# Routing four groups of tokens inside the second low-rank layer, and reordering the shared loop

## What was changed

The second low-rank layer takes over the norm, the gate, the choice, the ranking and the placing of groups 0 to 3, and GpSimd sends groups 0 to 2 there. The shared loop of the first mixture stage takes the tiles of groups 4 to 7 first, routing only these, and then those of groups 0 to 3. In both mixture stages one group is late instead of two; the second weights are loaded inside the shared block; the wait for the early rows moves to ScalarE in the next block, into which the tables of slots move too; and TensorE loads expert numbers every 4 tiles instead of every 12. The layer's own weights are loaded again ahead of it, in one block with the norm and the mixture's small tables, and its loops (those of the first low-rank layer too) are unrolled.

```diff
-LATE_GROUPS = 2
+LATE_GROUPS = 1
+ROUTED_FIRST, SENT_FIRST = 4, 3
 # lora_ffn, VectorE: loops unrolled, and for the second layer (ahead is set)
+                    if leads(n - 5):
+                        routing.choose(dve, n - 5)
 ...
-                        norm.statistics(x4, h)
+                        last = norm.statistics(x4, h)
+                        if ahead:
+                            last.then_inc(stats_ready, 1)
+                        if leads(h):
+                            dve.wait_ge(stats_ready, h + 1)
+                            norm.of_tiles(runs, GT * h, GT, run_work[:, 0:GT], run_bits[:, 0:GT])
+                            for t in range(GT * h, GT * (h + 1)):
+                                norm.apply_tile(X, dispatch.rows(h)[:, t % GT, 0:DIM], t).then_inc(rows_ready, 1)
+                    if leads(n - 5):
+                        dve.wait_ge(lora_made, min(n, GROUPS))
+                        routing.place(dve, n - 5, rank_cols)
+                if ahead:
+                    dve.wait_ge(stats_ready, GROUPS)
+                    norm.of_tiles(runs, GT * ROUTED_FIRST, TILES - GT * ROUTED_FIRST, run_work[:, :], run_bits[:, :])
 # GpSimd
+                    dispatch.send(pool, range(SENT_FIRST))
 # TensorE
+                        if leads(g - 5):
+                            routing.rank(pe, g - 5, rank_cols)
 ...
+                            if leads(g - 4):
+                                if j:
+                                    tile_logits(GT * (g - 4) + j - 1)
+                                turn_tile(GT * (g - 4) + j)
 # shared_and_dispatch
+    order = list(range(GT * routed, TILES)) + list(range(GT * routed))
+    late_routed = GROUPS - routed
 # SyncE, after the pieces of w13
+                    sp.dma_start(w2_lo[rows, k, :, :].bitcast(F32), of[rows_of, :, :]).then_inc(second_loaded, 16)
+                sp.wait_ge(second_loaded, 16 * 3)
 # GpSimd
-                dispatch.send(pool, range(GROUPS - LATE_GROUPS))
-                dispatch.wait_sent(pool, GROUPS - LATE_GROUPS)
+                dispatch.send(pool, range(sent, GROUPS - LATE_GROUPS))
 # split_second_and_pad: the loads of w2 are gone from it
             def _(act):
+                dispatch.wait_early_sent(act)
+                for e in range(EXPERTS):
                     nc.scalar.copy(w2[0][:, :, e, :], w2[1][:, :, e, :].bitcast(F32)).then_inc(hi_ready, 1)
 ...
 # VectorE: the tables of slots, from the shared block
             def _(dve):
+                end = Chain(dve, sem(name + "_end_links"), 64)
 ...
-            dispatch.wait_sent(pool, GROUPS)
+                dispatch.wait_late_sent(pool)
 # expert_tiles, TensorE
-                    if p == 0:
-                        from_tile = max(i - 4, 0) if isinstance(i, int) else i - 4
-                        number = min(i + long_turn, count) - from_tile if isinstance(i, int) else long_turn + 4
+                    if p % GT == 0:
+                        from_tile = max(i - GT, 0) if isinstance(i, int) else i - GT
+                        number = min(i + GT, count) - from_tile if isinstance(i, int) else 2 * GT
 # macaron_kernel
-                norm.finish(sem, "ffn2")
-                lora_ffn(nc, "ffn2", sem, X, norm, w_lora, w_dense, w_b[:, :], ident[:, :], iota8)
 ...
-            moe(nc, sem, "moe1", X, norm, ident[:, :], inp, (x_slots, y_dram), shares)
+            moe(nc, sem, "moe1", X, norm, ident[:, :], inp, (x_slots, y_dram), shares, follows_lora=True)
 ...
-            moe(nc, sem, "moe2", X, norm, ident[:, :], inp, (x_slots, y_dram), shares)
+            moe(nc, sem, "moe2", X, norm, ident[:, :], inp, (x_slots, y_dram), shares, follows_lora=False)
```

More of the change, by code:

```diff
@@ L120, in _, with of_tiles @@
                 self.finish_on_scalar(act)
[L122 to L127, removed]
+    def of_tiles(self, chain, first, n, work, bits):
+        vec = self.nc.vector
+        s = self.stats[:, bass.ds(first, n), :]
+        mean, var, rstd = (a[:, bass.ds(first, n)] for a in (self.mean, self.var, self.rstd))
         vec.tensor_tensor(mean, s[:, :, 1], s[:, :, 4], ALU.add)
@@ L159, with lora_ffn @@
 LA = LER + LORA_E
-def lora_ffn(nc, name, sem, X, norm, w_lora, w_dense, w_b, ident, iota8):
+def lora_ffn(nc, name, sem, X, norm, weights, ident, space=None, ahead=None):
+    w_lora, w_dense, w_b, iota8 = weights
     with ExitStack() as mem:
         def sb(n, shape, dt=F32):
+            if space:
+                return space(shape, dt)
             return mem.enter_context(nc.sbuf_tensor(f"{name}_{n}", shape, dt))
@@ L183, in lora_ffn, with leads, rank_cols, logits @@
         dense_made, out_made, added = sem(name + "_dense_made"), sem(name + "_out_made"), sem(name + "_added")
+        if ahead:
+            routing, dispatch, gate_w = ahead
+            tile_T = [sb(f"tile_T{p}", [P, KD, P]) for p in range(2)]
+            run_work, run_bits = sb("run_work", [P, TILES // 2]), sb("run_bits", [P, TILES // 2], I32)
+            ps_tile = ps("ps_tile", [P, 512])
+            stats_ready, run_links, rows_ready, tile_turned, tile_ready = (
+                sem(f"{name}_{n}") for n in ("stats_ready", "run_links", "rows_ready", "tile_turned", "tile_ready"))
+        def leads(g):
+            return ahead and 0 <= g < ROUTED_FIRST
+        def rank_cols(a, b):
+            return ps_lora[:, 1, 2 * LA + a:2 * LA + b]
+        def logits(a, b):
+            return ps_tile[:, DIM + a * EXPERTS:DIM + b * EXPERTS]
         def lora_cols(j, a, b):
@@ L192, in _, with normalize @@
                 rstd_col = norm.rstd[:, 0:1]
-                def turn(u, p):
-                    n = 2 * u + p
+                def normalize(n):
+                    if n >= 2:
+                        dve.wait_ge(xT_made, n - 1)
+                    norm.apply(X[:, GT * n:GT * (n + 1), :], xn[:, n % 2], n).then_inc(xn_ready, 1)
+                if ahead:
+                    runs = Chain(dve, run_links, Norm.RUN_LINKS * (ROUTED_FIRST + 1))
+                    runs.item(0)
+                    routing.begin(dve)
+                normalize(0)
+                for n in range(GROUPS + 3):
+                    if live(n + 1, GROUPS):
+                        normalize(n + 1)
                     if live(n - 2, GROUPS):
@@ L239, in turn, with _ @@
                         dve.wait_ge(added, h + 1)
-                        norm.statistics(x4, h)
-                steps(dve, GROUPS, turn, tail=3, head=2)
+                        last = norm.statistics(x4, h)
+                        if ahead:
+                            last.then_inc(stats_ready, 1)
[7 more added lines that the diff above has]
+                        routing.place(dve, n - 5, rank_cols)
+                if ahead:
+                    dve.wait_ge(stats_ready, GROUPS)
+                    norm.of_tiles(runs, GT * ROUTED_FIRST, TILES - GT * ROUTED_FIRST, run_work[:, :], run_bits[:, :])
+            if ahead:
+                @block.gpsimd
+                def _(pool):
+                    dispatch.send(pool, range(SENT_FIRST))
             @block.scalar
             def _(act):
-                def step(u, p):
-                    g = 2 * u + p
+                for g in range(GROUPS + 2):
                     if live(g - 2, GROUPS):
@@ L252, in step @@
                         nc.scalar.copy(twT[:, :], ps_twT[:, :]).then_inc(twT_ready, 1)
+                    if leads(g - 4):
+                        for t in range(GT * (g - 4), GT * (g - 3)):
+                            if t >= 2:
+                                act.wait_ge(routing.logits_ready, t - 1)
+                            act.wait_ge(tile_turned, t + 1)
+                            nc.scalar.copy(tile_T[t % 2][:, :, :], pairs_of_rows(ps_tile[:, 0:DIM])).then_inc(tile_ready, 1)
                     if live(g - 1, GROUPS):
@@ L259, in step, with turn_tile, tile_logits @@
                         act.wait_ge(xT_made, g + 1)
-                        nc.scalar.copy(xT[:, p], ps_xT[:, :, :]).then_inc(xT_ready, 1)
-                steps(act, GROUPS, step, tail=2, head=2)
+                        nc.scalar.copy(xT[:, g % 2], ps_xT[:, :, :]).then_inc(xT_ready, 1)
+                    if leads(g - 4):
+                        routing.score(act, g - 4, logits(0, GT).rearrange("p (t e) -> p t e", t=GT))
             @block.tensor
             def _(pe):
-                def step(u, p):
-                    g = 2 * u + p
+                def turn_tile(t):
+                    pe.wait_ge(rows_ready, t + 1)
+                    if t % GT == 0 and t:
+                        pe.wait_ge(routing.scores_ready, t // GT)
+                    for k in range(KD):
+                        last = nc.tensor.transpose(ps_tile[:, k * P:(k + 1) * P],
+                                                   dispatch.rows(t // GT)[:, t % GT, k * P:(k + 1) * P], ident)
+                    last.then_inc(tile_turned, 1)
+                def tile_logits(t):
+                    pe.wait_ge(tile_ready, t + 1)
```

(179 more changed lines are left out.)

246 lines of the change are left out of this document (128 added, 118 removed).

## What the kernel has to compute

```python
x = x + 0.5 * low_rank_ffn(layernorm(x))      # dense + top-2 of 8 low-rank experts
x = x + attention(layernorm(x))
x = x + 0.5 * low_rank_ffn(layernorm(x))      # the second low-rank layer
x = x + 0.5 * moe(layernorm(x))               # first mixture stage
x = x + memory_layer(layernorm(x))            # an exponential smear along the sequence
x = x + 0.5 * moe(layernorm(x))               # second mixture stage

def moe(x):                                   # 16 routed experts, top 4, and a shared one
    scores = sigmoid(x @ gate_w.T) + gate_b
    weights, indices = top_k(scores, 4)
    weights = weights / weights.sum(-1)
    shared = silu(x @ w1s) * (x @ w3s) @ w2s
    routed = sum_k weights[k] * (silu((x @ w1[e]) * (x @ w3[e])) @ w2[e])   # e = indices[k]
    return shared + routed
```

## The kernel as it stood

| | us |
|---|---|
| median of 3 runs (1973.93 to 1974.38) | 1974.21 |
| the profiled execution | 1974.22 |
| its span | 1972.4 |
| PE busy | 1429.6 (72%) |
| DVE busy | 1338.9 (68%) |
| ACT busy | 831.3 (42%) |
| POOL busy | 782.3 (40%) |

### Its profile

How to read it: one execution, slowest core, us unless ns; L and a number is a source line. 1 busy time by engine, 2 the same in 40 slices (tenths; PEclk the granted TensorE clock), 3 DMA queues, 4 the chain that set the end, 5 groups by cost and what they waited for, 6 DMA issues and landing times. The chain is left out here.

```text
span 1972.4 us, 38968 instructions
## 1 busy us (share of the span) xinstructions
PE 1429.6 (72%) x9504; PEld 1114.3 (56%) x9505; DVE 1338.9 (68%) x3681; ACT 831.3 (42%) x2114; POOL 782.3 (40%) x951
## 2 busy tenths in 40 slices
PE   3979999998797830299999907797840199999900
PEld 3968333335695620299999903355630199999900
DVE  5854677775585871288888868975880288888867
ACT  1134666664123621266666602123630266666600
POOL 0000443443000776444444465400776444444443
PEclk9989899999798975599999957998985599999955
DMA  3028344440002534644444352201533644444356
GB/s 119 1 86 266 116 97 94 95 94 7 0 1 60 162 128 143 212 128 123 126 125 123 107 199 86 86 0 57 160 129 132 223 126 124 123 127 125 107 203 233
DMA packets 170787, 229.47 MB, mean 116 GB/s; under 512 B 66294, under 2 KB 123990, under 8 KB 170070
## 3 DMA queue, kind: packets, MB, share of 16 engines
q1 hardware_dynamic: 139142, 149.90, 27.4%
q0 software_dynamic: 26112, 73.44, 10.2%
q10 hardware_dynamic: 5456, 5.25, 0.8%
HBM read 134.10 MB, written 103.28 MB: 120 GB/s over the span
## 5 line engine op out<-in xcount | busy, mean ns | idle before, releaser
L835 POOL DMA_INDIRECT x_slots<-moe_early_rows,moe_slot_i x192 | 200.2, 1043 | 293.4 <-DVE moe_slot_i L986 236.1
L1284 PE MATMUL moe_routed_ps_x<-ident,moe_late_rows 128*128 128x128 f32 x576 | 112.6, 277 | 242.6 <-DMA moe_late_rows<-x_slots 220.4
L1197 POOL DMA_INDIRECT y_rows<-moe_late_rows,work x192 | 186.0, 969 | 257.6 <-DVE moe_late_rows L1262 250.5
L606 DVE TENSOR_SCALAR at_w<-at_s 128x1024 f32<-128x1024 f32 x144 | 174.9, 1222 | 66.0 <-PE at_s L625 65.4
L1294 PE MATMUL moe_routed_ps_h<-moe_w_hi,moe_routed_xT_hi 128*128 x576 | 212.3, 369 | 0.3
L1284 PEld LDWEIGHTS moe_routed_ps_x<-ident,moe_late_rows 128*128 128x128 f32 x576 | 69.8, 141 | 248.1 <-DMA moe_late_rows<-x_slots 221.4
L576 ACT ACTIVATE at_w<-at_s,threshold 128x1024 f32<-128x1024 f32 x144 | 160.7, 1117 | 88.1 <-PE at_s L625 88.1
L1315 PE MATMUL moe_routed_ps_y<-moe_w_hi,moe_routed_hT_hi 112*128 x576 | 186.6, 324 | 1.2 <-DVE moe_routed_hT_hi L1255 1.2
L1294 PE MATMUL moe_routed_ps_h<-moe_w_lo,moe_routed_xT_hi 128*128 x576 | 187.3, 325 | 0.0
L1294 PE MATMUL moe_routed_ps_h<-moe_w_hi,moe_routed_xT_lo 128*128 x576 | 187.0, 325 | 0.0
L1242 DVE TENSOR_TENSOR moe_routed_xT_lo<-moe_routed_ps_x,moe_routed_xT_hi 128x256 fp32r<-128x256 f32 x288 | 122.0, 424 | 93.3 <-ACT moe_routed_xT_hi L1211 85.2
(11 more groups left out here) (235 smaller groups left out, 3688.6 us busy)
## 6 DMA issues: line engine op xcount, KB each, us to landing
moe_late_rows<-x_slots SPq DMA_DIRECT2D x288, 128.0 KB, 2.3
parts<-pr_parts SPq DMA_DIRECT2D x16, 1024.0 KB, 6.1
sm_sm_combine_rows<-y_rows SPq DMA_DIRECT2D x32, 512.0 KB, 5.2
combine_rows<-y_rows SPq DMA_DIRECT2D x32, 512.0 KB, 6.5
moe_w_lo<-in_w SPq DMA_DIRECT2D x64, 176.0 KB, 2.6
Q<-parts SPq DMA_DIRECT2D x96, 64.0 KB, 2.5
K<-parts SPq DMA_DIRECT2D x96, 64.0 KB, 3.3
at_Q<-parts SPq DMA_DIRECT2D x96, 64.0 KB, 2.5
```

The lines of the kernel that those rows point to most:

```text
L606: evacuate(dve, it, k, 1, lambda out, s: nc.vector.tensor_scalar(out, s, -THRESHOLD, 0.0, ALU.add, ALU.max))
L835: self.nc.gpsimd.indirect_dma_start(out=self.x_slots[:, :], out_offset=bass.IndirectOffsetOnAxis(ap=self.slot_i[:, g, j, k:k + 1], axis=0) ...
L1197: nc.gpsimd.indirect_dma_start(out=y_dram[:, :], out_offset=bass.IndirectOffsetOnAxis(ap=dest[i % DESTS], axis=0), in_=y[i % Y_WAYS], in_o ...
L1284: last = nc.tensor.transpose(ps_x[p % 2][:, k * P:(k + 1) * P], rows[p % ROWS_AHEAD][:, k * P:(k + 1) * P], ident)
```

## Forecast, written ahead of the run

The prediction took GpSimd's (Pool's) sends to bound the first mixture stage and VectorE the low-rank layer. From 1974 us it took 31 for the first mixture stage and 6 for the second: 1937 us, range 1912 to 1962.

## On the chip

Faster: a run takes 1.2% less time than it did.

The changed kernel takes 1950.06 us (median of 4 runs, 1946.25 to 1956.37) against 1974.07 us before: ratio 0.9883, 95% interval 0.9856 to 0.9911. The profiled execution took 1948.91 us, with a span of 1947.2. It was forecast faster, at 1937 us.

A forecast was written before the change was run, and what follows sets the result against it.

The forecast's parts named there:

- the main mechanism: First mixture stage: experts start where GpSimd's sends end; three groups' sends moved into the low-rank layer, 31 us saved.
- The layer's price: Second low-rank layer, bounded by VectorE: choosing, placing, norm and its application for four groups add 42 us in all.
- the items named: Low-rank layer, per group: choosing 3.6 us, placing about 1.5 us, a norm and its application about 5 us.
- the longer load: Load before the second low-rank layer: 4 us more, so the shared loop starts near 664 instead of 612.
- The shared block: First mixture stage: loop some 91 us instead of 106, then second weights' load and barrier; last stage begins near 763.
- The block before the experts: First mixture stage's last part: 16 sends (21 us) and some 9 us for landing, 30 us instead of 49.8.
- The second mixture stage: It keeps its sends and loses only the wait and an overlap: 6 us saved.
- an overlap: Second mixture stage: lost together with the wait, 6 us saved by both; not described further.
- the loads of expert numbers: TensorE's register loads in the expert stages, every 4 tiles instead of 12, 8 values instead of 16: about zero.
- half a gap each: Expert stages: each smaller load costs half of one of today's gaps (11 cost 11.1 us), 6 us more per stage.
- a case in which the load hides: Expert stages: TensorE's loads of expert numbers hidden wholly, 11 us less.

## Review

### Why the prediction was right, and where it was not

The direction, the main mechanism and the range held: 1937 us was forecast, 1912 to 1962, and 1950 measured. Forecast were 37 us, measured 24 (25.2 in the profiled spans). The chance of 0.9 for faster holds for a gain of any size: neither the 1.2% measured nor the 1.9% forecast reaches 2%. The main cause of the gain is the one named: GpSimd's sends, about 1.3 us each, set when the experts of the first mixture stage can start, and 48 of 128 now run while the low-rank layer computes. With these sends alone put back into the shared block the kernel took 1996 us, more than the 1972 of the kernel before on that chip; with neither routing nor sends in the layer it took 1982 (one execution each). So the sends ahead bring 45 us between the layer and the experts, and the routing that they need takes 12; the rest of the change brings 8 there.

That the time came within 13 us is partly luck, for errors went opposite ways. The experts of the first stage started 38 us earlier than before the change, 8 earlier than forecast (785.7 against 794); the two expert stages took 15 us more than forecast, and the second mixture stage saved 5 less.

- The layer's price. Forecast: 42 us more on VectorE for four groups, since VectorE bounds the layer in exchange with TensorE. The layer, from its first normalization to the shared block, grew from 92.9 us to 127.4; without the norm block of about 7 us that lay behind it before, it grew by some 41. The size was right, though the items named, 10.1 us a group, make only 40. That VectorE bounds the layer was assumed: the row before has TensorE busier (73.80 us against 57.36), but VectorE's busy time grew by 38 us, TensorE's by 20, and the layer about as much as VectorE's. Wrong was that GpSimd would end the layer's block, near 657 (and 657 with 4 us for the longer load is 661, not the 664 stated): the first send came at 581.9, the third group's last ended at 643, and VectorE's last norm, done at 647.6, ended the block, half a microsecond ahead of the next, just as in the kernel with nothing sent in the layer. The shared loop started 16 us earlier than forecast.
- The shared block. Forecast: a loop of 91 us, then the second weights and the barrier, for which the forecast's own times leave 8. The loop took 93.5 (648.1 to 741.6); the load then held the block to 754.4, for 12.7 us. With its wait moved into the next block the way from layer to experts was 10 us shorter, and the kernel took 1938.75 us (ratio to the kernel before 0.9833 instead of 0.9883).
- The block before the experts. Forecast 30 us with one late group, measured 31.4, where it was 49.4.
- What lay ahead of the layer. The first low-rank layer ended 5.7 us earlier, which the forecast had not looked at; the longer load ahead of the second took 7 us more, where 4 were forecast. The second layer so started 2 us late.
- The second mixture stage. Forecast 6 us, through a wait for the early rows that is taken out of the shared block, and an overlap. Measured 1.4 (shared block to experts 211.5 us before, 210.1 after). GpSimd stands 10.12 us between the last early and the first late send without that wait; it stood 10.55 with it. The step that failed: the wait was not what cost the time.
- The step that failed most: the loads of expert numbers on TensorE, every 4 tiles instead of 12, of which the forecast said "I take about zero". They cost 6.9 and 8.0 us in the two expert stages, 15 of the 37 us forecast. With the loads put back to every 12 tiles the kernel took 1936.81 us (ratio to the kernel before 0.9823 instead of 0.9883) and both stages 308 us. The forecast had nearly the right price in it, half a gap each, 6 us more per stage, and averaged it with a case in which the load hides, for which no row spoke.

### What to carry to other kernels

Where one engine's serial stream ends a stage, move the start of that stream, not only the arithmetic around it: routing four groups in the layer before cost 12 us by itself, and sending three of them there brought 45. Price a break in a pipelined loop by the distance of its iterations and not by the idle time that the waits show, for the iteration behind it is late too (2.08 to 2.20 us instead of 2.00): a stage with 29 gaps of 8.9 us in all took 6.9 us more than one with 11 gaps of 11.1. And look at what a shortened block now waits for at its end: here a load that had been put into its shadow held it, and moving the wait out of the block brought 10 us.

### What the runs showed of the hardware that was not expected

Where GpSimd's sends were the last work of a shared block, GpSimd stood about 10 us between its last indirect DMA there and its first of the next block, whether the program waited for the rows to land (10.57 and 10.55 us in the kernel before) or not (10.12 us in the second mixture stage of the changed kernel, 10.13 in the first one with no sends in the layer, and 10.13 with neither routing nor sends there). It is hardly the landing: in the kernel before the early sends landed a median of 2.6 us after their issue. Nor is it a fixed price: after the low-rank layer, whose block VectorE ended, the same step took 5.59 us, and after a shared block that VectorE seems to have ended 9.54. What makes up the 10 us was not taken apart. The Trainium skill, Perfetto Trace Analysis, section "DMA Instruction — SWDGE (GPSIMD)", says that the shown end of such an instruction is the end of making its descriptors, not of moving the data. The traces agree: a send is shown with 0.97 us, and two late ones of the changed kernel landed a median of 9.6 us after their issue, beside the padding rows.

Loading 8 expert numbers into TensorE's registers cost 0.53 us in the running pipeline (0.76 at the loop's turn), loading 16, always at the loop's turn, cost 1.25. By these two sizes the cost follows the count of numbers more than the count of loads: a stage's loads had become 36 instead of 12, its numbers 288 instead of 192, and the cost by this pace, over 12 tiles, 1.82 us instead of 1.25.
